# Query and key projections of the first attention behind the front, from split F32R operands

### Which function is being tuned?

```python
q = apply_rope(x @ Wq.T + bq)      # 32 heads of 64
k = apply_rope(x @ Wk.T + bk)      # 8 heads of 64
v = x @ Wv.T + bv
scores = causal(q @ k.T * 64 ** -0.5 * key_weights)
out = softmax(scores) @ v
x = x + out @ Wo.T + bo
```

### What does the change do?

Behind the front (all items that are not in `START`: 34 items, of 17 weight blocks called pairs here), a key or query item no longer multiplies float32 weights by float32 `xin`. Both are split into a high F32R part (a ScalarE copy) and a low one (a GpSimd subtraction of the high part from the original), and the item is three F32R products per chunk: high by high, high by low, low by high. `xin` is split once, in two halves, in the front. Each pair's weights, 128x256, are split some units ahead of their first use, at units 1, 5, 8, 11 and 13, into one of two buffers. Values, scores and the output product stay as they are.

To have room, the third `mod` buffer and the tile `ahead` are allocated only from the MoE stage on, and that stage's first `hid` buffers have a tile of their own. Accesses `mod[:, i]` become `mod[i]` with the same contents; of those the lines in two of the modulation helpers are left out below.

```diff
@@ -109,11 +109,7 @@
     unread = keep("unread", [P, NL])
     gain = keep("gain", [P, NB])
-    mod = keep("mod", [P, 3, CH, NT])
-
-    wqkv = keep("ahead", [P, 2, CH, 3 * P])
-    w1 = wqkv[:, 0, :, :]
-    fw = wqkv[:, 0, :, :].rearrange("p a b -> p (a b)")[:, 0:CH * C].rearrange("p (a b) -> p a b", a=CH)
+    mod = [keep("mod0", [P, CH, NT]), keep("mod1", [P, CH, NT])]

     scan_inputs, scan_work = ExitStack(), ExitStack()
@@ -213,7 +209,7 @@
         else:
             dstep.wait()
-            dstep.mark(dve.scalar_tensor_tensor(out=part(mod[:, l % 3], i), in0=den, scalar=1e8, in1=sums[:, k, 0, :],
+            dstep.mark(dve.scalar_tensor_tensor(out=part(mod[l % 3], i), in0=den, scalar=1e8, in1=sums[:, k, 0, :],
                                                 op0=ALU.min, op1=ALU.mult))

@@ -304,7 +300,7 @@
         for b in (n // 2 * 2, n // 2 * 2 + 1):
             x = xin[:, n % 2, b * T:(b + 1) * T]
-            ins = dve.scalar_tensor_tensor(out=x, in0=x, scalar=gain[:, b:b + 1], in1=mod[:, l % 3, n % 2, b * T:(b + 1) * T],
+            ins = dve.scalar_tensor_tensor(out=x, in0=x, scalar=gain[:, b:b + 1], in1=mod[l % 3][:, n % 2, b * T:(b + 1) * T],
                                            op0=ALU.mult, op1=ALU.mult)
         if n % 2:
@@ -463,12 +459,14 @@
             oT = sb("oT", [P, OT, NT])
             cols = sb("cols", [P, 32])
+            x_hi, x_lo = sb("x_hi", [P, CH, NT], F32R), sb("x_lo", [P, CH, NT], F32R)
+            w_hi, w_lo = sb("w_hi", [P, 2, CH, P], F32R), sb("w_lo", [P, 2, CH, P], F32R)
             ps_t = st.enter_context(nc.psum_tensor("ps_t", [P, 2, 512], F32))
             ps_p = st.enter_context(nc.psum_tensor("ps_p", [P, HALF], F32))
...
             names = ("w_wo ld_rope proj_done proj_evac s_ready max_ready exp_done recip_ready norm_done "
                      "pt_ready pt_act o_ready o_evac wo_done wo_added rope_done t1_ready swap_k swap_q_even "
-                     "swap_q_odd swap_k_first swap_q_first cols_ready bias_added").split()
+                     "swap_q_odd swap_k_first swap_q_first cols_ready bias_added x_high x_low w_high w_low").split()
             s = {n: sem("A_" + n) for n in names}
             block = st.enter_context(nc.Block())
@@ -523,6 +521,19 @@
             def swap_q(i):
                 return s[("swap_q_even", "swap_q_odd")[i % 2]]
+
+            SPLIT_AT = {1: 3, 5: 0, 8: "k", 11: 1, 13: 2}
+            pairs = [(0, 2), (0, 3)] + [(c + k, m) for c in range(L0_PAIRS - 1)
+                                        for k, m in ((1, 0), (1, "k"), (1, 1), (1, 2), (1, 3))]
+            item_of = lambda m, h: "k%d" % h if m == "k" else "q%d%d" % (m, h)
+            raw_of = lambda m: wk if m == "k" else wq[:, m]
+
+            def pair_at(c, u):
+                if (c, u) == (0, 0):
+                    return 0, 2
+                if u not in SPLIT_AT or (u > 1 and c == LAST):
+                    return None
+                return c + (u > 1), SPLIT_AT[u]

             heads = lambda x, n: x.rearrange("p (b t) -> p b t", b=n)
@@ -604,12 +615,28 @@
                                        ALU.mult).then_inc(s["norm_done"], 1)

-                for p in range(FIRST_PIECES, NP):
-                    first_bonus(pool, p)
+                def x_split(h):
+                    pool.wait_ge(s["x_high"], h + 1)
+                    half = slice(h * HALF, (h + 1) * HALF)
+                    pool.tensor_tensor(x_lo[:, :, half], xin[:, :, half], x_hi[:, :, half], ALU.subtract).then_inc(s["x_low"], 1)
+
+                def w_split(n, m):
+                    i = pairs.index((n, m))
+                    pool.wait_ge(s["w_high"], i + 1)
+                    pool.tensor_tensor(w_lo[:, i % 2], raw_of(m), w_hi[:, i % 2], ALU.subtract).then_inc(s["w_low"], 1)
+
+                first_bonus(pool, FIRST_PIECES)
+                first_bonus(pool, FIRST_PIECES + 1)
+                x_split(0)
+                first_bonus(pool, FIRST_PIECES + 2)
                 pool.wait_ge(s["ld_rope"], 32)
+                x_split(1)
+                w_split(0, 2)
                 for c in range(L0_PAIRS):
                     for u in range(NU):
                         norm(c * NU + u)
+                        if u and pair_at(c, u):
+                            w_split(*pair_at(c, u))
                         if u == 3 and c:
                             piece_sum(pool, *next_piece(2 * c - 1), 0)
@@ -658,6 +685,19 @@
                     ins.then_inc(s["proj_evac"], 1)

+                def x_split(h):
+                    act.wait_ge(xin_ready, 2 * l + h + 1)
+                    half = slice(h * HALF, (h + 1) * HALF)
+                    act.activation(x_hi[:, :, half], xin[:, :, half], ACT.Identity).then_inc(s["x_high"], 1)
+
+                def w_split(n, m):
+                    i = pairs.index((n, m))
+                    act.wait_ge(w_late if m in (2, 3) else w_early, 16 * n + 16)
+                    if i >= 2:
+                        old = pairs[i - 2]
+                        act.wait_ge(s["proj_done"], order[old[0], item_of(old[1], 1)] + 1)
+                    act.activation(w_hi[:, i % 2], raw_of(m), ACT.Identity).then_inc(s["w_high"], 1)
+
                 def exps(g):
                     act.wait_ge(s["max_ready"], g + 1)
@@ -686,6 +726,11 @@
                         ch = p - FIRST_PIECES - 1
                         act.activation(xT[:, ch, :], xT[:, ch, :], ACT.Identity, bias=vec("bo0", ch)).then_inc(s["bias_added"], 1)
+                    if p == FIRST_PIECES + 1:
+                        x_split(0)
+                    if p == NP - 1:
+                        w_split(0, 2)
+                        x_split(1)
                     for what in START[2 * (p - FIRST_PIECES):2 * (p - FIRST_PIECES) + 2]:
                         evac(0, what)
@@ -871,11 +918,19 @@
                                                 xin[:, k, h * HALF + t * P:h * HALF + t * P + P], wv[:, k, :],
                                                 start=(k == 0), stop=(k == CH - 1))
-                    else:
+                    elif i < len(START):
                         w = wk if what[0] == "k" else wq[:, int(what[1])]
                         for k in range(CH):
                             ins = pe.matmul(ps[:, :], w[:, k, :], xin[:, k, h * HALF:(h + 1) * HALF],
                                             start=(k == 0), stop=(k == CH - 1))
+                    else:
+                        pair = pairs.index((n, "k" if what[0] == "k" else int(what[1])))
+                        pe.wait_ge(s["w_low"], pair + 1)
+                        pe.wait_ge(s["x_low"], 2)
+                        for k in range(CH):
+                            for j, (w, x) in enumerate(((w_hi, x_hi), (w_hi, x_lo), (w_lo, x_hi))):
+                                ins = pe.matmul(ps[:, :], w[:, pair % 2, k, :], x[:, k, h * HALF:(h + 1) * HALF],
+                                                start=(k + j == 0), stop=(k == CH - 1 and j == 2))
                     ins.then_inc(s["proj_done"], 1)

@@ -1382,13 +1437,13 @@
             tokeni, sloti = sb("tokeni", [P, JW], U32), sb("sloti", [P, JW], U32)

-            flat = lambda x: x.rearrange("p c t -> p (c t)")
+            flat = lambda x: x[:, :, :].rearrange("p c t -> p (c t)")
             pieces = lambda x, n: x.rearrange("p (n c) -> p n c", n=n)
-            xrows = pieces(flat(mod[:, 0])[:, 0:RING * C], RING)
-            h = pieces(flat(mod[:, 0])[:, RING * C:(RING + 2) * C], 2)
+            xrows = pieces(flat(mod[0])[:, 0:RING * C], RING)
+            h = pieces(flat(mod[0])[:, RING * C:(RING + 2) * C], 2)
             tok = pieces(flat(fside[:, :, :]), 8)
-            rows = tok, pieces(flat(mod[:, 0]), 8)
-            hid = [mod[:, 2, 0, :], mod[:, 2, 1, :], mod[:, 1, 0, :], mod[:, 1, 1, :], xin[:, 0, :], xin[:, 1, :]]
+            rows = tok, pieces(flat(mod[0]), 8)
+            hid = [x[:, c, :] for x in (sb("hid", [P, CH, NT]), mod[1], xin) for c in range(CH)]
             wide = pieces(hid[1], 8)
             hid_hi, hid_lo = ([same[:, 8 * k:8 * k + 8, :].rearrange("p a b -> p (a b)")] +
@@ -2962,13 +3017,19 @@
     stage_l0_attn(0)
     l0_weights.close()
+    from_moe = ExitStack()
+    mod.append(from_moe.enter_context(nc.sbuf_tensor("mod2", [P, CH, NT], F32)))
+    wqkv = from_moe.enter_context(nc.sbuf_tensor("ahead", [P, 2, CH, 3 * P], F32))
+    w1 = wqkv[:, 0, :, :]
+    fw = wqkv[:, 0, :, :].rearrange("p a b -> p (a b)")[:, 0:CH * C].rearrange("p (a b) -> p a b", a=CH)
     stage_moe(1, "L0")
     spent.extend(moe_sems.values())
...
     stage_l1_ffn(3)
     stage_l2_attn(4)
+    stage_l2_ffn(5)
+    from_moe.close()
     scan_inputs.close()
-    stage_l2_ffn(5)
     scan_work.close()
     early = routed_ahead()
```

(4 more changed lines are left out.)

### Where does the old version spend its time?

One profiled execution on the slowest core, in us unless ns is written; L12 is line 12 of the kernel. 1 busy time (PEld: TensorE's weight loads), 2 busy tenths in 40 slices (PEclk: granted clock), 3 DMA queues, 4 the chain that ended last, 5 costly groups with the idle time before them and its releaser, 6 DMA issues. The chain is left out here.

```text
span 1262.7 us, 17290 instructions
## 1 busy us (share of the span) xinstructions
PE 1174.6 (93%) x5894; PEld 820.7 (65%) x5894; DVE 918.2 (73%) x1859; ACT 654.2 (52%) x1531; POOL 529.8 (42%) x457
## 2 busy tenths in 40 slices
PE   6989999999998999999989998999999997688998
PEld 2455656556556767433358884899999993247777
DVE  8867777676757997983453334699999999976544
ACT  3267776767655554733525442544444445914442
POOL 1057776676532231541035331355555541232561
PEclk9989999999999999999979998999999999889999
DMA  2132222121111102400155432111111102024123
GB/s 101 32 82 60 51 55 56 43 60 25 34 37 33 43 21 58 163 1 1 57 204 180 170 128 80 54 33 37 34 35 35 35 6 79 8 103 145 64 75 103
DMA packets 35494, 82.67 MB, mean 65 GB/s; under 512 B 6336, under 2 KB 17731, under 8 KB 32848
## 3 DMA queue, kind: packets, MB, share of 16 engines
q1 hardware_dynamic: 29584, 70.50, 17.7%
q0 software_dynamic: 3744, 8.98, 2.3%
q10 hardware_dynamic: 2080, 2.10, 0.5%
HBM read 61.96 MB, written 10.35 MB: 57 GB/s over the span
## 5 line engine op out<-in xcount | busy, mean ns | idle before, releaser
L196 POOL TENSOR_TENSOR sums<-scans 128x512 f32<-128x512 f32 x56 | 75.3, 1345 | 300.8 <-DVE scans L179 191.1
L603 POOL TENSOR_TENSOR probs<-probs,stats 128x512 f32<-128x512 f32 x64 | 84.8, 1325 | 105.9 <-DVE stats L775 105.9
L665 ACT ACTIVATE probs<-ps_s,stats 128x256 f32<-128x256 f32 (+1 forms) x256 | 104.4, 426 | 29.6 <-DVE stats L769 29.3
L213 DVE RECIPROCAL sums<-sums 128x256 f32<-128x256 f32 x56 | 97.4, 1740 | 21.6 <-POOL sums L201 21.6
L769 DVE CUSTOM_DVE_ANT_0 ps_s<-ps_s,mask 128x256 f32<-128x256 f32 (+1 forms) x256 | 83.2, 386 | 25.7 <-PE ps_s L901 25.4
L201 POOL TENSOR_TENSOR sums<-sums,terms 128x512 f32<-128x512 f32 x56 | 76.0, 1357 | 4.4
L2642 PE MATMUL K_ps_kvp<-K_wqkv_hi,K_xin_hi 128*128 128x256 f32 x256 | 74.7, 292 | 0.0
L672 ACT ACTIVATE probT<-ps_t 128x768 f32<-128x768 f32 x64 | 52.2, 816 | 40.7 <-PE ps_t L912 40.7
L877 PE MATMUL ps_p<-xin,wkvq 128*128 128x512 f32 x144 | 69.3, 604 | 4.0 <-ACT qraw L654 2.0
L2642 PE MATMUL K_ps_kvp<-K_wqkv_lo,K_xin_hi 128*128 128x256 f32 x256 | 72.3, 282 | 0.0
L2642 PE MATMUL K_ps_kvp<-K_wqkv_hi,K_xin_lo 128*128 128x256 f32 x256 | 72.2, 282 | 0.0
(11 more groups left out here) (496 smaller groups left out, 3395.3 us busy)
## 6 DMA issues: line engine op xcount, KB each, us to landing
E_fc<-l_fc_dram SPq DMA_DIRECT2D x16, 1024.0 KB, 7.5
qswap<-qraw SPq DMA_DIRECT2D x60, 128.0 KB, 2.3
ahead<-l_wqkv_dram SPq DMA_DIRECT2D x16, 384.0 KB, 3.2
L3we<-L_we_dram SPq DMA_DIRECT2D x8, 608.0 KB, 8.4
L0wgu<-L_w_dram SPq DMA_DIRECT2D x14, 256.0 KB, 2.6
wkvq<-w_l0a_dram SPq DMA_DIRECT2D x4, 512.0 KB, 4.1
wo<-w_l0a_dram SPq DMA_DIRECT2D x4, 512.0 KB, 3.6
chosen_out_scratch<-R_zeros SPq DMA_DIRECT2D x8, 256.0 KB, 5.5
```

What stands on the lines that cost most here:

```text
L196: pstep.mark(pool.tensor_tensor(sums[:, k, :, :], scans[:, k, :, 0, :], scans[:, k, :, 1, :], ALU.add))
L213: dstep.mark(dve.reciprocal(den, den))
L603: pool.tensor_tensor(p1, p1, rs[:, 0:2].unsqueeze(2).to_broadcast([P, 2, T]), ALU.mult)
L665: ins = act.activation(dst[:, i % 2, :], src[:, i % 2, :], ACT.Exp, bias=stats[:, g % 4, 4 + i:5 + i], scale=-1.0, accum_out=stats[:, g % ...
```

### How fast was the old version?

| what | value |
|---|---|
| device time, median of 3 (lowest to highest) | 1263.73 us (1258.35 to 1267.84) |
| the profiled execution, time and span | 1264.46 us, 1262.7 us |
| mean granted TensorE clock | 0.977 |
| PE busy | 1174.6 us (93%) |
| DVE, ACT, POOL busy | 918.2, 654.2, 529.8 us |
| L877, key and query items, matmul records | 160 (144 to `ps_p`, 16 to `ps_o`) |
| L604, POOL, tensor_tensor 128x256, mean of 64 | 856 ns |
| PE's waits for others, 60 to 345 us | 12.2 us in 12 waits |

### What happened to the run time?

The edit cost 0.68% of the run time.

The change makes the kernel slower: 1272.83 us (median of 8 runs, 1268.35 to 1274.0) against 1263.35 us, a ratio of 1.0068 with a 95% interval of 1.0051 to 1.0086. The profiled executions have spans of 1272.1 and 1262.7 us.

The account below looks back on a forecast made before the run. The prediction took TensorE to bound the first attention. From 1263.7 us it took 8.5 us for cheaper items and added 2.5 us for late units and input splits, giving 1257.7 us; it predicted 1257.5 us, range 1250 to 1266 us.

Parts of the forecast that it names:

- The price of an item: Key and query items behind the front: 1.72 us before, 1.47 us after, saving 0.25 us each, about 8.5 us over 34.
- TensorE is the bound, the others have over 10 us free: First attention: TensorE busy 50.00 and 49.34 of 50 us, so time taken from it comes off if other engines keep up.
- 2 us for late units: Units 1, 8 and 11, weight split beside an item: ACT some 0.4 us late, items' bank freed late; 2 us counted.
- 0.5 us for the splits of the input, where POOL and ACT mostly wait: In the front: splitting the input adds 0.5 us, as POOL and ACT mostly wait there.
- The move of the buffers costs nothing: Moved buffers: claimed to add no time.
- The strongest way to the other side: POOL's 15 us of subtractions all ahead of the normalisation TensorE waits for: 1270 us; slower by over 1% had chance 0.04.

### Why was the prediction wrong?

The kernel became 9.5 us slower, 1272.8 us against 1263.4 us, where 1257.5 us were forecast. In what follows a pair is one of the four passes over a pair of key heads, 16 units each, an item is a 128x512 block of keys or queries, and the splits are the high and low parts that ScalarE and GpSimd make. The main cause of the measured outcome: the attention's units were not bound by TensorE with room to spare, but were just in step with a chain through GpSimd (normalisation, rotary product), VectorE (rotary add, scan, row maxima) and ScalarE (exponentials, evacuation), and the change lengthened that chain while it shortened only TensorE. With all the splits but the old float32 products the kernel took 1272.95 us, with all the splits and the F32R products 1272.83 us: the splits set the time and the faster products did nothing for it. With the F32R products but nearly all splits left out it took 1266.2 us, and its attention was 1.8 us shorter than before where 11 us were to be had. With three quarters of GpSimd's rotary product left out of the changed kernel it took 1255.1 us, and with the low part of the input and the later weight splits left out as well, 1247.8 us.

- **The price of an item: right in kind, a little low.** The forecast was 1.72 us before, 1.47 us after, 0.25 us an item and 8.5 us saved over 34 items. A unit with an item went from 4.18 to 3.86 us, 0.32 us, 11 us over all. (The forecast's own 3.85 us for such a unit was met, but it doesn't follow from 0.25 us an item, which gives 3.93 us.) The Trainium skill, page "FP8 and Floating Point Precision", section "TensorE Precision Notes", gives four passes through the array for true FP32; the trace agrees in size: a float32 product of 512 columns took 0.86 us (two records, 0.43 us apart), 3.7 times the 0.23 us of an F32R one.
- **"TensorE is the bound, the others have over 10 us free": the step that failed.** TensorE's 50.00 and 49.34 busy us of 50 in two stretches were the ground for it. A busy share of 50.00 says that TensorE waited for nothing at its old pace, not that it wouldn't at a faster one. In the third pair of the kernel before VectorE already idled 0.9 us until GpSimd's rotary product was done, and in unit 11 it started the row maxima 2.0 us after the scores began; with three quarters of that product left out it was 1.0 us. With nearly all the splits left out, the kernel with the F32R products won 0.9 us in that pair instead of 3.2 us, and had three kinds of waits of 2.6 us together where the kernel before had one of 0.7 us.
- **"2 us for late units": far too small, and the wrong engine.** The prediction looked at ScalarE's own work, and at units 1, 8 and 11, where a weight split stands beside an item; units 8 and 11 of the third pair were not late at all (3.85 and 3.86 us). In the changed kernel's third pair alone the gain of 3.2 us turned into a loss of 0.6 us, so 3.8 us went into waits: 1.2 us in unit 12 behind a late evacuation, 1.0 us in unit 10 for the low part of the key weights, 0.7 us in unit 9, 0.6 and 0.5 us in units 1 and 4, with 0.2 us given back in unit 15. The weight splits' share is 1.5 us in that pair (75.6 us with them, 74.1 us without); the other 2.3 us are lost without them too, to the chain alone.
- **"0.5 us for the splits of the input, where POOL and ACT mostly wait": wrong by a factor of five.** The front grew from 25.3 to 27.9 us. GpSimd was idle there, but VectorE was not, and the two GpSimd subtractions, of 2.8 and 2.9 us, stretched a VectorE scan from 0.66 to 2.77 us and an add from 0.69 to 2.72 us; of this 1.6 and 1.0 us reached the first scores. Without the two subtractions the front took 25.8 us and the kernel 1269.0 us. The Trainium skill, page "SBUF — State Buffer", section "SBUF: two separate sides", says that a VectorE operation with two SBUF inputs and a GpSimd operation that reads SBUF share a port pair as an exclusive lock; the trace agrees, since both VectorE operations ended 0.5 us behind the GpSimd one, 0.1 us less than their own length.
- **"The move of the buffers costs nothing": right.** With it alone the ratio to the kernel before was 0.9998, with an interval of 0.9976 to 1.0021.
- **The strongest way to the other side, 1270 us by GpSimd's subtractions ahead of the normalisation,** named the right engine, but it got no chance of its own (the 0.04 was for over 1% slower, above 1276 us), and its 1270 us lay beyond the forecast's range, which ended at 1266 us. It came near the measured time partly by luck: its mechanism was the subtractions' own 15 us ahead of the normalisation, and the delay came by the rotary product behind a subtraction, by the subtraction the key item itself waits for, and by VectorE being held in the front.

The sum of the traces: 2.6 us in the front, 3.4 us in the first three pairs, 0.2 us back in the fourth, 5.8 us in the attention. By cause: the faster products were worth 10.9 us (34 x 0.32 us), 9.1 us of that didn't arrive even with nearly all splits left out (the attention was then 1.8 us shorter), and the splits, of weights and input, added 7.6 us. The first pair is the least certain part: the granted clock was 0.90 from 72 to 138 us against 0.96 in the kernel before (busy times by engine, first after, then before). In the changed kernel a stretch of 3.4 us at the lower level, 1.2 GHz, from 122.4 us, and another from 139.4 us at the start of the second pair, followed waits of TensorE of 1.8 and 1.7 us, and a unit at each took 1.9 us more than before.

```profile
72.00:138.00 66.00, 55.28 (x362) 39.15 (x360) 44.30 (x146) 47.06 (x158) 51.24 (x41) 0.90 0.24 61
```

```profile
72.00:138.00 66.00, 59.78 (x386) 37.78 (x383) 46.44 (x160) 48.36 (x160) 49.60 (x38) 0.96 0.26 65
```

Open: the medians differ by 9.5 us and the attentions by 5.8 or 8.2 us, as one takes the first or the second trace of the kernel before. The rest can't be told from the scatter outside the attention. Part of that scatter is the clock: of the eight executions of the changed kernel three with a mean granted clock of 0.980 or 0.981 took 1268.4 to 1268.9 us, and five with 0.972 to 0.976 took 1272.6 to 1274.0 us. For the same reason it stays open why the kernel without nearly all the splits was still 2.5 us above the kernel before, although its attention was 1.8 us shorter than in the first of those traces (0.6 us longer than in the second).

### What carries over to other kernels?

An engine that is 99% busy is only the bound at its present pace. Before work is taken off it, look at how late the others deliver: the 0.9 us that VectorE idled before its rotary add, and the 2.0 us from the start of the scores to the row maxima, twice the 1.0 us of most other units of that pair, stood in the trace before the change. And a trade of TensorE time for work on GpSimd is paid by VectorE as well: price each GpSimd operation by what VectorE does beside it, not by GpSimd's own idle time.

### What did the runs show of the hardware?

A GpSimd subtraction of 128x1024, begun at 46.35 us, held a VectorE scan of 0.66 us, begun 0.6 us later, until it had ended, while a scan that started together with it took its usual 0.67 us. It also works the other way: GpSimd's normalisation of 128x512 took 1.93 us where VectorE's rotary product had begun 0.15 us ahead of it (258.28 us), and 1.04 us where it began 0.13 us ahead of VectorE's rotary add (263.92 us). There the add took 1.99 us; where no GpSimd operation was ahead of it, 1.20 us.

A kernel that was run twice without any change differed by 4.2 us outside the attention and by 2.2 us in its first pair from one trace to the other. A change worth half a per cent is read from stretches at full granted clock, such as the third pair, which took 74.97, 74.85 and 74.95 us in the three traces with nothing changed in the attention.
